# Attention scores of a four-part block in 64x64 array tiles, with tokens in natural order

## The diff under test

The partition axis of the scores is now two sequences (64 tokens each) in their natural order. `qm` with its zeros is gone: ScalarE copies q once into `qT`. A step `S` makes two units at once by four matmuls, each with 64 contraction rows (half of the heads), 64 stationary columns (the tokens of one sequence) and 512 moving columns (8 heads x 64 keys of `kbd`, which GpSimd builds at twice the size), into two PSUM banks. v and the output have their pairs of heads laid out accordingly, with the same matmul shapes, and `oT` is copied at once. The orders of all engines are written out for all eight groups (`T2.3` is step T2 of group 3), without a hardware loop. The layernorms are as they were.

```diff
-ROWG = 4
-HPG = HEADS // ROWG
+ROWT = 2
+HPR = HEADS // ROWT
+PPR = PAIRS // ROWT
+HALF = P // ROWT
...
-PE_ORDER = (
-    """S2+1 H0+2 E14+2 E15+2 C_x4+2 T0+1 W3+2 F_v+2 B_T+1 C_kr+2 W4+2 T1+1 B_gate+1 E0+1 W5+2 E1+1 S3+1 G1+2 V0+1 E2+1
...
+PE_ORDER = """
+    W_qkv.0 W_sq.0 F_ctx.0 F_k.0 F_T.0 F_q.0 F_v.0 S0.0 W_small.0 F_ctx.1 W0.0 W1.0 W2.0 F_k.1 W3.0 T0.0 S1.0 W4.0
+    W5.0 F_T.1 W6.0 T1.0 V0.0 F_q.1 F_v.1 V1.0 T2.0 S0.1 O0.0 T3.0 Y0.0 W7.0 C_ctx.0 V2.0 V3.0 O1.0 Y1.0 F_ctx.2
+    T0.1 F_k.2 S1.1 F_T.2 T1.1 B_T.0 V0.1 F_q.2 V1.1 B_gate.0 E0.0 E1.0 T2.1 S0.2 E2.0 E3.0 O0.1 T3.1 E4.0 Y0.1 E5.0
+    E6.0 E7.0 V2.1 V3.1 E8.0 T0.2 E9.0 S1.2 O1.1 E10.0 G0.0 Y1.1 E11.0 T1.2 H0.0 E12.0 F_v.2 E13.0 E14.0 E15.0 T2.2
+    V0.2 V1.2 B_T.1 G1.0 T3.2 B_gate.1 E0.1 H1.0 O0.2 E1.1 F_ctx.3 Y0.2 E2.1 F_k.3 E3.1 E4.1 C_T.0 F_T.3 E5.1 C_q.0
+    F_q.3 E6.1 C_s.0 E7.1 V2.2 E8.1 V3.2 S0.3 E9.1 C_p.0 E10.1 O1.2 C_y.0 Y1.2 E11.1 E12.1 G0.1 E13.1 E14.1 H0.1
+    S1.3 E15.1 C_x4.0 F_v.3 B_T.2 T0.3 C_kr.0 G1.1 B_gate.2 E0.2 E1.2 C_v.0 H1.1 T1.3 E2.2 V0.3 C_u.0 F_ctx.4 E3.2
...
+def steps(order, stage):
+    for entry in order:
+        name, _, group = entry.partition(".")
+        n = int(name[1:]) if name[1:].isdigit() else None
+        stage(name[0] if n is not None else name, n, int(group or 0))
...
-        headmask = sb("headmask", [P, HPG, SEQ])
+        headmask = sb("headmask", [P, HPR, SEQ])
...
-        qm = sb("qm", [P, BPG, 2, 2, SEQ])
-        kbd = sb("kbd", [P, BPG, HPG, SEQ])
-        vxh = sb("vxh", [P, BPG, 2, 4, 2, HD + 1], F16)
-        vxl = sb("vxl", [P, BPG, 2, 4, 2, HD + 1], F16)
+        qT = sb("qT", [P, TOK])
+        kbd = sb("kbd", [P, BPG, HPR, SEQ])
+        vxh = sb("vxh", [P, TILES, PAIRS, 2, 2, HD + 1], F16)
+        vxl = sb("vxl", [P, TILES, PAIRS, 2, 2, HD + 1], F16)
...
         def v_src(b, m):
-            v = ps[SEQ * b:SEQ * b + SEQ, F0, 0:TOK].rearrange("p (n c) -> p n c", c=SEQ)
-            return v.rearrange("p n (h m d) -> p n h m d", m=2, d=HD)[:, :, :, m, :]
+            v = ps[SEQ * b:SEQ * b + SEQ, F0, 0:TOK].rearrange("p (n j m d) -> p n j m d", j=PAIRS, m=2, d=HD)
+            return v[:, :, :, m, :].rearrange("p n j d -> p (n j) d")
 
         def v_half(buf, b, m):
-            v = buf[SEQ * m:SEQ * m + SEQ, TILES * b:TILES * b + TILES, :, :, m, 0:HD]
-            return v.rearrange("p t g h d -> p (t g) h d")
+            v = buf[SEQ * m:SEQ * m + SEQ, :, :, b, m, 0:HD]
+            return v.rearrange("p t j d -> p (t j) d")
+
+        def o_view():
+            return ps[:, AO, 0:4 * PAIRS * (HD + 1)].rearrange("p (j b m w) -> p j b m w", b=2, m=2, w=HD + 1)
...
-                    pool.tensor_tensor(kbd[:, n, :, :], spread(kT[:, bass.ts(n, SEQ)].unsqueeze(1), 1, HPG),
+                    pool.tensor_tensor(kbd[:, n, :, :], spread(kT[:, bass.ts(n, SEQ)].unsqueeze(1), 1, HPR),
...
-                    act.wait_ge(cleared, 3)
-
                     act.wait_ge(qT_ps, at(i, 1, 1))
-                    for g in range(ROWG):
-                        rows = slice(32 * g, 32 * g + 32)
-                        act.activation(qm[rows, :, g % 2, g // 2, :],
-                                       ps[rows, F0, TOK:2 * TOK].rearrange("p (b t) -> p b t", b=BPG),
-                                       ACT.Copy).then_inc(qm_sb, 1)
+                    wait(act, s_ps, at(i, UNITS, 0))
+                    act.activation(qT[:, :], f0[:, TOK:2 * TOK], ACT.Copy).then_inc(qT_sb, 1)
...
                 if name == "O":
                     act.wait_ge(oT_ps, at(i, TILES, n + 1))
-
-
-                    for g in range(2):
-                        for b in range(2):
-                            act.activation(oT[SEQ * g:SEQ * g + SEQ, n % 2, SEQ * b:SEQ * b + SEQ],
-                                           ps[SEQ * b:SEQ * b + SEQ, AO, 384 + SEQ * g:384 + SEQ * g + SEQ],
-                                           ACT.Copy).then_inc(oT_sb, 1)
+                    wait(act, y0_ps, at(i, TILES, n - 1))
+                    act.activation(oT[:, n % 2, :], ps[:, AO, 384:512], ACT.Copy).then_inc(oT_sb, 1)
...
-            dve.memset(qm[:, :, :, :, :], 0.0).then_inc(cleared, 1)
...
-                    o = ps[:, AO, 0:288].rearrange("p (b g h w) -> p b g h w", b=2, g=2, w=HD + 1)
-                    for g in range(2):
-                        half = slice(SEQ * g, SEQ * g + SEQ)
-                        done = dve.reciprocal(rden[half, :, :], o[half, :, g, :, HD])
+                    for b in range(2):
+                        half = slice(SEQ * b, SEQ * b + SEQ)
+                        done = dve.reciprocal(rden[half, :, :], o_view()[half, :, b, :, HD])
                     done.then_inc(own["rden"], 1)
                 if name == "O":
-                    o = ps[:, AO, 0:288].rearrange("p (b g h w) -> p b g h w", b=2, g=2, w=HD + 1)
                     dve.wait_ge(own["rden"], at(i, TILES, n + 1))
 
                     wait(dve, oT_ps, at(i, TILES, n - 1))
-                    for g in range(2):
-                        half = slice(SEQ * g, SEQ * g + SEQ)
-                        dve.tensor_tensor(onorm[half, n % 2, :].rearrange("p (b h d) -> p b h d", b=2, d=HD),
-                                          o[half, :, g, :, 0:HD],
+                    for b in range(2):
+                        half = slice(SEQ * b, SEQ * b + SEQ)
+                        dve.tensor_tensor(onorm[half, n % 2, :].rearrange("p (j m d) -> p j m d", m=2, d=HD),
+                                          o_view()[half, :, b, :, 0:HD],
                                           spread(rden[half, :, :].unsqueeze(3), 3, HD), ALU.mult).then_inc(o_nrm, 1)
...
                 if name == "S":
                     if first:
                         pe.wait_ge(wt_sb, 1)
-                    pe.wait_ge(qm_sb, at(i, ROWG, ROWG))
-                    pe.wait_ge(kbd_sb, at(i, BPG, n + 1))
-
-                    wait(pe, s_sub, at(i, UNITS, n - 1))
-                    for g in range(2):
-                        done = pe.matmul(ps[:, SC + n % 2, 256 * g:256 * g + 256], qm[:, n, g, :, :], kbd[:, n, :, :],
-                                         start=True, stop=True)
-                    done.then_inc(s_ps, 1)
+                    pe.wait_ge(qT_sb, at(i, 1, 1))
+                    pe.wait_ge(kbd_sb, at(i, BPG, 2 * n + 2))
+
+                    wait(pe, s_sub, at(i, UNITS, 2 * n))
+                    for r in range(ROWT):
+                        rows = slice(HALF * r, HALF * r + HALF)
+                        for b in range(2):
+                            done = pe.matmul(ps[SEQ * b:SEQ * b + SEQ, SC + r, :],
+                                             qT[rows, bass.ts(2 * n + b, SEQ)], kbd[rows, 2 * n + b, :, :],
+                                             start=True, stop=True)
+                        done.then_inc(s_ps, 1)
...
-                    t, b = divmod(n, 2)
+                    t, r = divmod(n, ROWT)
                     if n == 0:
                         pe.wait_ge(v_lo, at(i, VPARTS, VPARTS))
-                    if b == 0:
+                    if r == 0:
 
                         wait(pe, x1_sb, at(i, TILES, t))
                     pe.wait_ge(p_lo, at(i, UNITS, n + 1))
-                    for c in range(4):
-                        o = ps[:, AO, 0:288].rearrange("p (b g h w) -> p b g h w", b=2, g=2, h=4)[:, b, :, c, :]
-                        vh = vxh[:, TILES * b + t, :, c, :, :].rearrange("p g m w -> p g (m w)")
-                        vl = vxl[:, TILES * b + t, :, c, :, :].rearrange("p g m w -> p g (m w)")
+                    for c in range(PPR):
+                        j = PPR * r + c
+                        o = ps[:, AO, bass.ts(j, 4 * (HD + 1))]
+                        vh = vxh[:, t, j, :, :, :].rearrange("p b m w -> p (b m w)")
+                        vl = vxl[:, t, j, :, :, :].rearrange("p b m w -> p (b m w)")
                         pe.matmul(o, ph[:, n % 2, c, :], vh, start=True, stop=False)
                         pe.matmul(o, ph[:, n % 2, c, :], vl, start=False, stop=False)
                         done = pe.matmul(o, pl[:, n % 2, c, :], vh, start=False, stop=True)
...
+                    if n == 0:
+                        pe.wait_ge(xh_sb, at(i, 1, 1))
+                        pe.wait_ge(xl_sb, at(i, 1, 1))
```

More of the change, by code:

```diff
@@ L65 @@
[L65 to L77, removed]
@@ L105 @@
[L105 to L109, removed]
+PE_ORDER = """
[6 more added lines that the diff above has]
+    S1.3 E15.1 C_x4.0 F_v.3 B_T.2 T0.3 C_kr.0 G1.1 B_gate.2 E0.2 E1.2 C_v.0 H1.1 T1.3 E2.2 V0.3 C_u.0 F_ctx.4 E3.2
+    F_k.4 C_ctx.1 V1.3 T2.3 C_T.1 F_T.4 E4.2 E5.2 T3.3 C_q.1 O0.3 F_q.4 E6.2 C_s.1 E7.2 Y0.3 E8.2 V2.3 V3.3 S0.4
+    E9.2 C_p.1 E10.2 O1.3 C_y.1 Y1.3 E11.2 G0.2 E12.2 H0.2 E13.2 E14.2 F_v.4 S1.4 E15.2 C_x4.1 T0.4 B_T.3 C_kr.1
+    B_gate.3 E0.3 G1.2 E1.3 C_v.1 H1.2 T1.4 E2.3 C_u.1 V0.4 F_ctx.5 E3.3 C_ctx.2 F_k.5 V1.4 T2.4 C_T.2 F_T.5 E4.3
```

(71 more changed lines are left out.)

117 lines of the change are left out of this document (38 added, 79 removed).

## The program it belongs to

```python
def _L0_xattn_ref(x, context, Wq, Wk, Wv, Wo, bo):       # 16 heads of 8
    q = (x @ Wq.T).reshape(b, t, h, s) * e ** (-0.25)
    k_ = (context @ Wk.T).reshape(b, tc, h, s) * e ** (-0.25)
    v = (context @ Wv.T).reshape(b, tc, h, s)
    attn = jax.nn.softmax(jnp.einsum('bthd,bchd->bhtc', q, k_), axis=-1)
    return jnp.einsum('bhtc,bchd->bthd', attn, v).reshape(b, t, e) @ Wo.T + bo

# _L0_ffn_ref: top 2 of 8 experts by softmax(x @ Wg.T); each a * sigmoid(b) of x @ W1[e].T + b1[e], then Wo, bo
# _L1_xattn_ref: one head, causal, q and k by the same Wq, v = k
# _L1_ffn_ref: sigmoid(xr @ W_r.T) * (relu(xk @ W_k.T) ** 2 @ W_v.T), xr and xk mixed with the token before

x = x + _L0_xattn_ref(_layernorm(x), ctx_1024, ...)      # x, ctx_1024: 32 x 64 x 128, f32
x = x + _L0_ffn_ref(_layernorm(x), ...)
x = x + _L1_xattn_ref(ctx_1024, _layernorm(x), ...)
x = x + _L1_ffn_ref(_layernorm(x), ...)
```

## Baseline

| | us |
|---|---|
| median of 3 runs | 304.47 |
| lowest, highest | 301.9, 305.83 |
| span of the profiled execution (its own time is this span) | 299.9 |
| PE busy | 252.1 (84%) |
| DVE busy | 243.9 (81%) |
| ACT busy | 216.0 (72%) |
| POOL busy | 140.5 (47%) |

### One profiled run, no edit

One profiled execution on the slowest core, in us unless ns is written; L12 is line 12 of the kernel. 1 busy time (PEld: TensorE's weight loads), 2 busy tenths in 40 slices (PEclk: granted clock), 3 DMA queues, 4 the chain that ended last, 5 costly groups with the idle time before them and its releaser, 6 DMA issues. The chain is left out here.

```text
span 299.9 us, 6385 instructions
## 1 busy us (share of the span) xinstructions
PE 252.1 (84%) x1628; PEld 162.5 (54%) x1628; DVE 243.9 (81%) x869; ACT 216.0 (72%) x615; POOL 140.5 (47%) x237
## 2 busy tenths in 40 slices
PE   3739777998999989989899989999999979885554
...
DVE  4099989989999999999989999999899997663121
ACT  3408756988799969976898679879987985873201
POOL 5301311748464753666068555827473473482010
PEclk9999999999999999999999999999999999999555
...
GB/s 137 289 49 0 56 1 2 71 1 2 70 4 1 0 91 1 2 1 47 44 0 0 35 52 0 22 22 13 2 2 37 0 2 12 26 0 19 2 0 17
DMA packets 13887, 8.50 MB, mean 28 GB/s; under 512 B 1144, under 2 KB 12832, under 8 KB 13856
## 3 DMA queue, kind: packets, MB, share of 16 engines
...
## 5 line engine op out<-in xcount | busy, mean ns | idle before, releaser
L455 POOL TENSOR_TENSOR accp<-accp,wg 128x256 f32<-128x256 f32 x96 | 70.5, 735 | 48.3 <-ACT wg L552 44.4
L552 ACT ACTIVATE wg<-gb,comb 128x256 f32<-128x256 f32 x128 | 61.5, 504 | 8.0 <-DVE gb L795 4.0
L795 DVE SCALAR_TENSOR_TENSOR gb<-th,ps 128x256 f32<-128x256 f32 x128 | 52.7, 412 | 9.6 <-ACT th L542 8.5
L542 ACT ACTIVATE th<-ps 128x256 f32<-128x256 f32 x128 | 48.6, 382 | 12.2 <-PE ps L1003 10.6
L1001 PE MATMUL ps<-w1h,xh 128*128 128x512 f16 x128 | 49.0, 382 | 7.0 <-DVE gb L795 6.0
L1003 PE MATMUL ps<-w1h,xl 128*128 128x512 f16 x128 | 48.5, 379 | 0.0
L1002 PE MATMUL ps<-w1l,xh 128*128 128x512 f16 x128 | 48.5, 379 | 0.0
L941 PE MATMUL ps<-kbd,qm 128*128 128x256 f32 x128 | 35.4, 403 | 2.1 <-issue 1.8
L441 POOL TENSOR_TENSOR kbd<-kT,headmask 128x256 f32<-128x256 f32 x32 | 23.1, 736 | 14.8 <-ACT kT L492 14.8
L941 PEld LDWEIGHTS ps<-kbd,qm 128*128 128x128 f32 x128 | 24.0, 201 | 8.4 <-issue 3.4
L1001 PEld LDWEIGHTS ps<-w1h,xh 128*128 128x128 f16 x128 | 12.5, 98 | 20.0 <-DVE gb L795 15.3
...
## 6 DMA issues: line engine op xcount, KB each, us to landing
...
```

The lines of the kernel that those rows point to most:

```text
L455: pool.tensor_tensor(accp[:, t % 2, :], accp[:, t % 2, :], wg[:, n % GBUF, :], ALU.add).then_inc(acc_pool, 1)
L542: act.activation(th[:, n % GATES, :], ps[:, HB + n % 2, HID:UP], ACT.Tanh, scale=0.5).then_inc(th_sb, 1)
L552: act.activation(wg[:, n % GBUF, :], gb[:, n % GATES, :], ACT.Copy, scale=comb[:, t, e:e + 1]).then_inc(wg_sb, 1)
L795: dve.scalar_tensor_tensor(gb[:, n % GATES, :], th[:, n % GATES, :], 1.0, ps[:, HB + n % 2, 0:HID], ALU.add, ALU.mult).then_inc(g_sb, 1)
```

## A guess before measuring

VectorE, busy 28.48 of 30 us in the steady part, was taken as the firmer bound. The terms +3 -3 -2 -4 = -6 us led from 304.5 to 298.5 us, range 289 to 309.

## On the chip

| | before | after |
|---|---|---|
| median | 304.64 us (4 runs) | 311.71 us (4 runs) |
| lowest, highest | 301.9, 305.83 | 310.32, 312.27 |
| span of the profiled execution | 299.9 | 310.2 (the execution's time: 312.04) |

A forecast was written before the change was run, and what follows sets the result against it.

The forecast's parts named there:

- the first of these terms: First 30 us, where VectorE idles 12 us for want of work: the written-out orders were to gain 2 us.
- The one way to a slower kernel that was priced: Score passes: 64x64 tiles don't run at once, TensorE becomes the bound, +3.5 x 8, near 330 us; slower overall had 0.15.
- The draining part: Between 240 and 270 us, VectorE idle for 8 us: written-out orders give -4 us; last serial chain of about 27 us stays.
- TensorE relieved off the path: Score passes on TensorE: with four tiles at once, about 2 us a group goes away, nothing of it on VectorE.
- ScalarE: Copies on ScalarE: eight into oT become two, four into qm become one; some 2 us a group less, not on VectorE.
- GpSimd and its neighbour: Doubled kbd: about 3 us a group more on GpSimd, slowing VectorE beside it by about +3 us in all.
- The steady part: Steady part: relief of TensorE and ScalarE can only fill VectorE's idle 1.5 us in 30, about -3 us.
- nothing of that is on VectorE: Score passes: the roughly 2 us a group saved on TensorE if the tiles run at once takes no work off VectorE.

## Review

### Why the prediction was wrong: the rewritten head was taken for a gain

**Main cause, shown.** The prediction forecast 298.5 us; the kernel took 311.71. The kernel is slower than before because the head of the rewritten lists starts the first group late: SyncE loads its x and context behind all weights, and VectorE's and GpSimd's lists have other work, which waits for loads of its own, ahead of its first normalisation. The first layernorm began at 18.66 us instead of 3.99, the first score maximum came at 32.23 instead of 22.04, and the span grew from 299.9 to 310.2 us. With only the head of the five lists put back (the first group's loads and work ahead of the weights'), and the tiles and all later order kept, the kernel took 303.82 us, 0.9999 times the one before [0.9957, 1.0041]: 7.9 us less than changed, where the change had cost 7, and the gate logits of all eight groups came 6.6 to 7.1 us earlier. With only SyncE's entry put back it took 309.44: x was there at 3.99 us, but VectorE stood until 16.45 us for mixing weights that its list asks for next, and then 1.62 us more for GpSimd. In the kernel before, the late loads alone cost 4.3 us (308.26 for 303.95).

**A rival, the clock.** TensorE's granted clock fell to 0.83 between 30 and 40 us and to 0.66 between 50 and 60 in the changed kernel, where the kernel before kept 1.00. That isn't the cause: the kernel with its head put back fell further (0.59 between 20 and 30 us and again between 40 and 50) and took 7.9 us less.

**The step that failed.** "The written-out orders can act where VectorE idles for want of work: 12 us in the first 30 ... I give them -2 and -4 us." Of the first of these terms the place was right and the sign wrong. 12 idle microseconds at the start were read as room for a better order, and nothing in them was held against the new order itself: SyncE's new list begins with `W_sq.0 W_w1.0`, and the first inputs stand fifth. In the first 30 us VectorE's work fell from 17.76 to 10.07 us instead of rising, and instead of 2 us gained the first group's gate logits came 13.8 us late (61.00 for 47.23), 7.0 of them by the rewritten head (54.04 with it put back). The one way to a slower kernel that was priced was that the tiles might not run at once; it was the lists instead. Stage by stage the two profiles add up: +13.8 us to the first group's logits, -1.5 from there to the last group's, -2.0 from there to the last write, +10.3 in all.

**The draining part.** The written-out orders had been given -4 us there. From the gate of the last group (VectorE's copy of its logits at 249.59 us before, 261.84 after) to the last write of the result (297.24, 307.51) it took 47.65 us before and 45.67 after: 2 us gained, half of it. The serial chain at the end stayed, with xnC at 0.36 us in it as before.

**TensorE relieved off the path.** Foretold: the four tiles run at once and save about 2 us a group. The score step for two units took 1.09 us after, where it took 1.03 for one (a unit is one sequence): four units 2.2 us for 4.1, and TensorE's busy time of the scores fell from 35.4 to 19.2 us in all, 2.0 us a group. Right, and VectorE, near its limit, got nothing of it directly.

**ScalarE.** Foretold: about 2 us a group. The copies took 25.7 us before (13.8 for oT, 11.9 for qm) and 7.5 after: 2.3 us a group. Right, and also not on VectorE.

**GpSimd and its neighbour.** Foretold: building a `kbd` block from 0.74 to 1.48 us, and VectorE slowed by 3 us in all. It took 1.27 us. In the changed kernel nothing was lost that way, VectorE's busy time being 242.2 us for 243.9: of its operations that work in SBUF, the two called xB and xnC even fell, from 0.66 to 0.37 us and from 0.54 to 0.47, while comb rose from 0.23 to 0.48. That fits new lists which put other instructions beside GpSimd; it was not tried. Where the lists were kept and kbd alone was doubled, the kernel took 309.7 us for 303.87, xnC 0.64 us for 0.54 and xB 0.78 for 0.66: there the price was about 5 us, more than foretold.

**The steady part.** Foretold: -3 us by filling VectorE's gaps. From the first group's logits to the last group's it took 202.4 us before and 200.8 after: 1.5 us gained, half of what was given. VectorE was busy 169.42 of the 180 us from 60 to 240, where it had been 170.01, so its gaps were not filled. That small number is a balance of two large ones that the prediction didn't see: with the tiles and the old lists the kernel took 320.99 us, 20 us more than the old lists written out without tiles (300.96); the new order gave most of that back (303.82 with its head put right). About 5 of the 20 are the doubled kbd, by the run that doubled it alone; the rest fits TensorE's 13.6 us of waits for emptied score banks at the tiled step (none in the changed kernel), which was seen and not tried by itself. So the tiled score is a coarser step with dependencies of its own, and "nothing of that is on VectorE" was true of the work and not of the order.

**What stays open.** Why writing out the old lists alone gives 2.9 us (ratio 0.9872 [0.9795, 0.9949]), when the loop covered two of thirteen steps. Whether the changed kernel has that gain in it isn't shown; if it has, tiles and new orders together are a loss of some 3 us even with the head put back (303.82 for 300.96). And why the kernel with its head put back isn't faster than before: its first logits still come at 54.04 us where they came at 47.23 (its first score maximum is 3.1 us late, so more than half of that arises between the two), with the second group's loads issued 5.7 us later than before; those loads were not moved on their own. Part of it may be the tiles: in the old lists, whose first loads are in the old order, they brought the first logits from 49.05 to 52.99 us.
